# The relational layer's edge sums, by halves of the columns, beside its matrix products

**Profiler page.** One profiled execution on the slowest core, in us unless ns is written; L12 is line 12 of the kernel. 1 busy time (PEld: TensorE's weight loads), 2 busy tenths in 40 slices (PEclk: granted clock), 3 DMA queues, 4 the chain that ended last, 5 costly groups with the idle time before them and its releaser, 6 DMA issues. The chain is left out here.

```text
span 4993.9 us, 53016 instructions
## 1 busy us (share of the span) xinstructions
PE 3551.2 (71%) x15494; PEld 2430.5 (49%) x15494; DVE 2765.9 (55%) x5366; ACT 931.0 (19%) x1250; POOL 1131.3 (23%) x1098
## 2 busy tenths in 40 slices
PE   1417777440799999999929989488615788944883
PEld 1216666220677777777723334346613432344772
DVE  4039975758765565555517755735575137433542
ACT  1012200243222222222210010111111100012431
POOL 4746657000374000000004420000000037202101
PEclk8759866665899999999969999799856899956986
DMA  2037624100122222222147840100100137216663
GB/s 73 4 85 173 157 73 136 34 0 4 49 78 87 77 90 88 89 78 86 61 134 245 272 171 33 50 30 36 50 4 17 36 102 198 65 42 168 225 217 123
DMA packets 207744, 467.04 MB, mean 94 GB/s; under 512 B 51340, under 2 KB 59852, under 8 KB 207414
## 3 DMA queue, kind: packets, MB, share of 16 engines
q0 software_dynamic: 96528, 223.90, 16.0%
q1 hardware_dynamic: 111012, 240.46, 14.5%
HBM read 376.31 MB, written 87.75 MB: 93 GB/s over the span
## 5 line engine op out<-in xcount | busy, mean ns | idle before, releaser
L2165 PE MATMUL l_ps<-l_w_low,l_left_high 128*125 128x512 f32 x1600 | 662.8, 414 | 0.0
L2165 PE MATMUL l_ps<-l_w_high,l_left_high 128*125 128x512 f32 x1600 | 647.6, 405 | 8.7 <-DVE l_left_low L2186 8.7
L2165 PE MATMUL l_ps<-l_w_high,l_left_low 128*125 128x512 f32 x1600 | 652.1, 408 | 0.0
L2186 DVE TENSOR_TENSOR l_left_low<-l_XT,l_left_high 128x1000 fp32r<-128x1000 f32 x200 | 240.2, 1201 | 481.5 <-ACT l_left_high L2104 480.3
L2246 PE MATMUL l_sum_ps<-l_g,l_onehot 128*125 128x512 f32 x672 | 318.5, 612 | 106.3 <-DVE l_onehot L2239 99.4
L2165 PEld LDWEIGHTS l_ps<-l_w_low,l_left_high 128*125 128x125 f32 x1600 | 297.8, 186 | 85.0 <-issue 0.2
L2165 PEld LDWEIGHTS l_ps<-l_w_high,l_left_high 128*125 128x125 f32 x1600 | 298.2, 186 | 81.3 <-DVE l_left_low L2186 9.2
L2165 PEld LDWEIGHTS l_ps<-l_w_high,l_left_low 128*125 128x125 f32 x1600 | 298.3, 186 | 70.8
L2122 ACT ACTIVATE l_out<-l_ps 125x512 f32<-125x512 f32 x200 | 119.8, 599 | 904.1 <-PE l_ps L2165 888.2
L2246 PEld LDWEIGHTS l_sum_ps<-l_g,l_onehot 128*125 128x125 f32 x672 | 112.9, 187 | 311.5 <-DVE l_U L2252 114.5
L2252 DVE TENSOR_TENSOR l_U<-l_U,l_sum_ps 125x1024 f32 x168 | 205.1, 1221 | 78.9 <-PE l_sum_ps L2246 78.5
(11 more groups left out here) (671 smaller groups left out, 7132.6 us busy)
## 6 DMA issues: line engine op xcount, KB each, us to landing
Y<-l_out SPq DMA_DIRECT2D x200, 250.0 KB
f_w<-in_L_ffn_w_dram SPq DMA_DIRECT2D x24, 2048.0 KB, 8.2
l_w<-in_L_gnn_weight_dram SPq DMA_DIRECT2D x16, 2048.0 KB, 10.3
f_results<-f_y SPq DMA_DIRECT2D x24, 500.0 KB
X<-in_x_dram SPq DMA_DIRECT2D x2, 5000.0 KB
pair_count<-pairs_counts POOLq DMA_DIRECT2D x5, 1220.7 KB, 16.1
l_counts<-pair_count SPq DMA_DIRECT2D x10, 610.4 KB
f_b<-in_L_ffn_b_dram SPq DMA_DIRECT2D x12, 500.0 KB
```

Of the source, the lines that this page charges most:

```text
L2165: last = pe.matmul(ps[u][:, :], a, b, start=m == 0, stop=m == len(todo) - 1)
L2186: dve.tensor_tensor(left_low[:, u, :, :], XT[:, :, (i * 2 + u) * R:(i * 2 + u + 1) * R], left_high[:, u, :, :].bitcast(F32), ALU.subtract) ...
```

**Starting point.**

| what | value |
|---|---|
| median of 3 runs | 5002.9 us |
| the profiled execution, its own time | 4995.98 us |
| its span in the profile | 4993.9 us |
| TensorE matmul busy | 3551.2 us, 71% of the span |
| VectorE busy | 2765.9 us, 55% |
| ScalarE busy | 931.0 us, 19% |
| GpSimd busy | 1131.3 us, 23% |
| one-hot of the edge pass (L2239), VectorE, 168 times | 340 ns each |
| low part of the left operand (L2186), VectorE, 200 times | 1201 ns each |
| emptying a product (L2122), ScalarE, 200 times | 599 ns each |
| matmul of a product (L2165), 4800 times | 405 to 414 ns each |

**Computes.**

```python
def _L1_gnn_ref(x, edge_index, edge_type, weight, root, bias, w_gate, b_gate):
    def _rgcn(x, edge_index, edge_type, weight, root, bias):
        src, dst = (edge_index[0], edge_index[1])
        msgs = x[src]
        out = x @ root + bias
        n = x.shape[0]
        for r in range(weight.shape[0]):
            mask = (edge_type == r).astype(x.dtype)
            sums = jax.ops.segment_sum(msgs * mask[:, None], dst, num_segments=n)
            cnt = jax.ops.segment_sum(mask, dst, num_segments=n)
            mean = sums / jnp.maximum(cnt, 1.0)[:, None]
            out = out + mean @ weight[r]
        return out
    u = _rgcn(x, edge_index, edge_type, weight, root, bias)
    z = jnp.concatenate([u, x], axis=1) @ w_gate + b_gate
    h = jnp.tanh(u) * z + x * (1.0 - z)
    return h
...
x = x + _L1_gnn_ref(_layernorm(x, axis=-1), edge_index, edge_type_8, ...)
```

**Patch.** The edge sums are made by halves of the columns. The 200 products are reordered: first the left halves of the 8 relations (80 products), then the right halves (80), then root and gate (40). Beside the first 80 stand all pair counts; of their two one-hots, the one of the destination is now written to memory in the first layer and read back by GpSimd in groups of eight tiles. Beside the next 80 stand the edge sums of the left halves, beside the last 40 those of the right halves. For each half of an edge tile ScalarE scales the gathered rows into a high part, VectorE makes the one-hot by a comparison (`hot`) and the low part, TensorE multiplies both parts by the one-hot with split operands, and VectorE adds the result. The accumulator `U` now lies where `X` lay, so `X` is stored to memory at the start of the products (`kept`) and comes back in the last step, and the root product is added straight from its bank. Loops are unrolled, and weights are loaded by chunks of 128 rows. Lines taken out are seen in the functions above.

```diff
+                        for q in range(QUADS):
+                            sp.wait_ge(hot_set, q + 1)
+                            sp.dma_start(K.hot_table[:, 4 * q * R:4 * (q + 1) * R], onehot[:, q % 4, :, :].rearrange("p j s -> p (j s)")
+                                         ).then_inc(hot_out[q % 4], 16)
...
                         def mark(q):
                             if q >= 4:
                                 dve.wait_ge(hot_turned, q - 3)
+                                dve.wait_ge(hot_out[q % 4], 16 * (q // 4))
                                 dve.wait_ge(out_set, q - 3)
...
 def relational_layer(nc, K, I):
...
+        Y = [K.scratch(f"Y{v}", [NR * N, HD]) for v in range(2)]
+        kept = K.scratch("l1_kept", [N, 2 * D])
...
+        U = K.X
+        relations = [(I["L1_gnn_weight"][r], v) for v in range(2) for r in range(NR)]
+        others = [(w, v) for w in (I["L1_gnn_root"], I["L1_gnn_w_gate"][D:2 * D, :]) for v in range(2)]
+        halves = [w.rearrange("(c p) n -> p c n", p=128)[:, :, v * HD:(v + 1) * HD] for w, v in relations + others]
+        kept_rows = lambda t, c0, c1: kept[t * R:(t + 1) * R, c0:c1]
+        product_rows = lambda h, t: Y[h // NR][h % NR * N + t * R:h % NR * N + (t + 1) * R, :] if h < 2 * NR else \
+            kept_rows(t, (h - 2 * NR - 2) * HD, (h - 2 * NR - 1) * HD)
...
+            W = 4
+            XT, w = sb2("XT", [128, KC, N]), sb2("w", [128, W, HD])
+            w_high, w_low = sb2("w_high", [128, 2, KC, HD], F32R), sb2("w_low", [128, 2, KC, HD], F32R)
...

...
+            def load(sp, q):
+                h, c = divmod(q, KC)
+                if h < len(halves):
+                    if q >= W:
+                        sp.wait_ge(w_split, q - W + 1)
+                    sp.dma_start(w[:, q % W, :], halves[h][:, c, :]).then_inc(w_in[q % W], 16)
...
+            def chunk_at(n):
+                return (n // T + 1) * KC + n % T - (T - KC) if n % T >= T - KC else None
...
+            def empty(act, n):
+                u = n % 2
+                act.wait_ge(multiplied, n + 1)
+                if not is_root(n // T):
+                    if stores(n):
+                        act.wait_ge(stored[u], 16 * stores(n))
+                    act.activation(out[:, u, :], ps[u][:, :], ACT.Copy).then_inc(copied[u], 1)
...
+            def split_chunk(dve, q):
+                h, c = divmod(q, KC)
+                if h < len(halves):
+                    v = h % 2
+                    dve.wait_ge(w_in[q % W], 16 * (q // W + 1))
+                    if c == 0 and h >= 2:
+                        dve.wait_ge(multiplied, (h - 1) * T)
+                    dve.tensor_copy(w_high[:, v, c, :], w[:, q % W, :])
+                    dve.drain()
+                    dve.tensor_tensor(w_low[:, v, c, :], w[:, q % W, :], w_high[:, v, c, :].bitcast(F32), ALU.subtract
+                                      ).then_inc(w_split, 1)
...
+            def product(pe, n, between):
+                h, u, v = n // T, n % 2, n // T % 2
+                if n % T == 0:
+                    pe.wait_ge(w_split, KC * (h + 1))
+                if n >= 2:
+                    pe.wait_ge(copied[u], n // 2)
+                pe.wait_ge(left_full, n + 1)
+                todo = [(a, b) for k in range(KC)
+                        for a, b in ((left_high[:, u, k, :], w_high[:, v, k, :]),
+                                     (left_high[:, u, k, :], w_low[:, v, k, :]),
+                                     (left_low[:, u, k, :], w_high[:, v, k, :]))]
+                for m, (a, b) in enumerate(todo):
+                    last = pe.matmul(ps[u][:, :], a, b, start=m == 0, stop=m == len(todo) - 1)
+                    if m == len(todo) - 1:
+                        last.then_inc(multiplied, 1)
+                    between(m)
+            LEFT = range(0, NR * T)
...
+                ends, starts = sb3("ends", [SLOT, RING, 8, R], BF16), sb3("starts", [SLOT, PACK, WIDE], BF16)
...
+                shares = [12] * 3 + [11] * 12 + [0]
...
+                        for e in range(PASSES * OCTETS):
+                            if e >= RING:
+                                pool.wait_ge(counted[PACK - 1], 2 * (e - RING + 1))
+                            o = e % OCTETS
+                            pool.dma_start(ends[:, e % RING, :, :].rearrange("p j s -> p (j s)"),
+                                           K.hot_table[:, 8 * o * R:8 * (o + 1) * R]).then_inc(ends_in[e % RING], 16)
+                            for j in range(2 * e, min(2 * e + 2, NT)):
+                                pool.indirect_dma_start(inv_edge[:, j, :], None, K.inv_count,
+                                                        bass.IndirectOffsetOnAxis(ap=K.by_dst[:, j, CROW:CROW + 1], axis=0)
+                                                        ).then_inc(c_fetched, 16)
+                            if e >= OCTETS and o == RING:
+                                counts_to_memory(e // OCTETS - 1)
+                        counts_to_memory(PASSES - 1)
+                        pool.wait_ge(c_fetched, 16 * NT)
+                        pool.wait_ge(counts_out, 16 * PASSES)
+                    @block.sync
+                    def _(sp):
+                        sp.dma_start(kept[:, D:2 * D].rearrange("(t p) d -> p t d", p=R), K.X[:, :, :]).then_inc(x_kept, 16)
+                        for q in range(W, KC):
+                            load(sp, q)
+                        load_for(sp, 2)
+                        for n in LEFT:
+                            load_for(sp, n + 3)
+                            if n == 2 * T:
+                                sp.wait_ge(x_kept, 16)
+                                for t in range(T):
+                                    sp.dma_start(U[:, t, :], I["L1_gnn_bias"].unsqueeze(0).broadcast_to([R, D])).then_inc(bias_in, 16)
+                            store(sp, n)
...
+                        def count(p, j):
...
+                            pe.wait_ge(built[u], f + 1)
+                            if j % 8 == 0:
+                                pe.wait_ge(ends_in[e % RING], 16 * (e // RING + 1))
+                            pe.matmul(pair_ps[:, ds(b, 1), 0:WIDE].rearrange("p a c -> p (a c)"), ends[:, e % RING, j % 8, :], starts[:, u, :],
+                                      start=False, stop=False, skip_group_check=True).then_inc(counted[u], 1)
...
+                            def between(m):
+                                if m % 2 and m // 2 < shares[i]:
+                                    count(p, first[i] + m // 2)
+                            product(pe, n, between)
...
+                        def mark(p, j):
+                            f, u = p * NT // PACK + j // PACK, j % PACK
+                            if f:
+                                dve.wait_ge(counted[u], f)
+                            dve.tensor_scalar(starts[:, u, :], nodes[:, p * WIDE:(p + 1) * WIDE], rec[:, j, SRCF:SRCF + 1],
+                                              None, ALU.is_equal).then_inc(built[u], 1)
+                        dve.memset(zeros[:, :], 0.0).then_inc(zeroed, 1)
+                        for q in range(KC):
+                            split_chunk(dve, q)
+                        dve.wait_ge(numbered, 1)
+                        for n in LEFT:
+                            low(dve, n)
+                            for j in range(shares[n % PER_PASS]):
+                                mark(n // PER_PASS, first[n % PER_PASS] + j)
+                            split_for(dve, n)
...
+                GR, HR, BANKS = 4, 4, 5
...
+                g_high, g_low, hot = (sb3(n, [SLOT, HR, c], F32R) for n, c in (("g_high", HD), ("g_low", HD), ("hot", R)))
...
+                START, RIGHT = NR * T, range(NR * T, STEPS)
+                RIGHTS = NR * T
+                beside = [0] * 2 + [3] * 12 + [2] * 66 + [0] * 3 + [5] * 20 + [4] * 17
...
+                        for s in range(2 * NT):
+                            v, j = divmod(s, NT)
+                            if s == NT:
+                                for u in range(2):
+                                    pool.wait_ge(stored[u], 16 * NR * T)
+                            if s >= GR:
+                                pool.wait_ge(halved, s - GR + 1)
+                            pool.indirect_dma_start(g[:, s % GR, :], None, Y[v],
+                                                    bass.IndirectOffsetOnAxis(ap=K.by_dst[:, j, YROW:YROW + 1], axis=0)
+                                                    ).then_inc(gathered[s % GR], 16)
...
+                    @block.scalar
+                    def _(act):
+                        def prepare(s):
+                            j = s % NT
+                            if s >= HR:
+                                act.wait_ge(summed, s - HR + 1)
+                            act.wait_ge(gathered[s % GR], 16 * (s // GR + 1))
```

(113 more changed lines are left out.)

205 lines of the change are left out of this document (111 added, 94 removed).

**Predicted.** TensorE was to bound the first two product stages and VectorE the last: 1441 us together, plus 25, 20 and 45 makes 1531, 107 less; about 7 given back. Predicted 4905 us, 4850 to 4970 in 8 of 10 cases.

**Effect.** The kernel now needs 0.65% more time.

The changed kernel takes 5039.97 us (median of 4 runs, 5037.0 to 5049.46) against 5001.43 us before (4 runs, 4999.05 to 5007.81): ratio 1.0065, 95% interval 1.0049 to 1.0081. It is slower by 39 us where 98 us less than the 5003 us of before were forecast. The profiled execution is the slowest of the four, 5049.46 us with a span of 5047.3 us, and that of before took 4995.98 us with a span of 4993.9 us, so the rows of the two lie 53 us apart and not 39.

A forecast was written before the change was run, and what follows sets the result against it.

The forecast's parts named there:

- the old stage: Products with counts before the change: TensorE busy 1211 of 1212 us, then 99 us of loads and a 327 us edge pass.
- Its rate for a product and its counts: TensorE starts a 512-column matmul every 0.23 us: 5.5 us for a product of 24, 0.13 us for each count.
- the first 80 products with all counts take 549 us: Left-half products beside all pair counts: TensorE's 440 us for products plus 109 us for counts.
- an allowance of 45 us for waits in all stages: Added to the three product stages: 45 us for waits of engines coupled tile by tile through rings of four.
- X stored ahead of the second half of the first weights: Start of the products: 25 us added for storing X, 5 MB, 32 us at 158 GB/s.
- The next 80 products: Right-half products beside left edge sums: TensorE 440 + 77 = 517 us, VectorE about 450 us, just below.
- The last 40: Root and gate products beside right edge sums: TensorE 297 us, VectorE 360, so VectorE sets about 375 us.
- 1.65 us for a half tile: VectorE's price in edge sums: low part and sum 0.61 us each, one-hot at most 0.34, with waits about 1.65.
- strongest way to the other side: Right-hand stages: VectorE at 2.2 us per half tile adds 17 and 92 us, about 5012 us; slower had chance 0.08.
- The 20 us for the join: Between the two blocks of 80 products: 20 us where the last counts must land and nothing hides it.
- the 7 us for the first layer and the gate's weights: Writing one-hots in the first layer and loading the gate's weights later give back about 7 us of the gain.

**Why the prediction was wrong.**

The main cause of the outcome is the new way of making the pair counts beside the first 80 products: the destination's one-hots come from memory on GpSimd's queue, two groups of eight at a time, and the source's stand in a ring of four, so that VectorE can be at most four counts ahead. With the counts made as in the kernel before, both one-hots on VectorE in rings of eight, the kernel took 4947.17 us in place of 5039.97, that is 93 us less, and was 1.1% faster than before. With both one-hots on VectorE but in rings of four it took 5003.93 us. So in this order the way through memory is worth 36 us and the ring of four, which the change also brought, 57. A deeper ring with the table in memory kept was not run, so the shares in the other order stay open. The second cause is the order on SyncE's queue, with X (5 MB) ahead of the first weights and ten bias loads ahead of a product's store. With X and the bias also moved a tile at a time the kernel took 4882.07 us, 65 us less again. Each of the two is larger than the 39 us that the change lost.

- The forecast said that TensorE bounds the old stage and that 426 us behind it go away. That was right: the edge pass and the loads ahead of it are gone, and TensorE's rate holds. Its rate for a product and its counts, from the distance of the matmuls, was right too: 549 us for 80, and with the counts made as before and X and the bias spread they took 545.5.
- The step that failed is the term "the first 80 products with all counts take 549 us". It is a sum of TensorE's work alone, and took 668.3. It holds only while one-hots are there in time. Of the excess of 119 us, about 26 is the wait at the bias loads at product 23. The four waits behind the counts' store on GpSimd's queue are another 36 (9.5 + 9.1 + 9.3 + 8.0); with this store issued by ScalarE right behind its copy of the counts, and nothing else changed, the kernel took 5002.68 us, 37 less. How much of that is the other queue and how much the earlier moment stays open. The rest is in smaller waits and in slower work: TensorE is busy for 578.0 us with the same 2780 matmuls that take 544.3 in the stage of 545.5, partly because the granted clock is 0.50 to 0.55 for 3.5 us behind each long wait, partly not: with rings of four and the clock at 1.00 they still took 574.2.
- What the rings of four cost was in the forecast only as an allowance of 45 us for waits in all stages. With both one-hots on VectorE in rings of four, X and the bias spread, this one stage took 613.2 us; with rings of eight, 545.5, so 68 us. Four counts are 4 x 0.57 = 2.3 us of TensorE, and two things do not fit in them. VectorE splits a weight chunk in its high and low parts and makes the low part of a left operand in a row, 0.42 + 0.69 + 1.19 us in their durations, which shows as 23 us more ahead of the products' first matmuls. And TensorE's own register load, one for each four counts, takes 0.31 us in the median but up to 2.8; it shows as 35 us ahead of the counts behind it, though VectorE had their one-hots ready in 41 of the 42 waits there. The forecast did not have this load at all.
- X stored ahead of the second half of the first weights was priced at 25 us. The mechanism was right, the size was off: from the zeroing of the banks to the first product it took 48.5 us where before it was 10, and VectorE waited 38.2 us in one piece. The ten bias loads, which stand on the same queue ahead of a product's store, were not in the sum at all, though they are in the diff. Spreading both alone gained only 33 us (5006.86): TensorE's waits for one-hots from memory rose from 48.3 to 66.6 us, and the 80 products took 669.3 us, no less than in the change.
- The next 80 products were forecast as bound by TensorE at 517 us; they took 532.2, with TensorE busy for 529. Of the 66 with two half tiles each 64 take 6.50 us, where 5.5 + 2 x 0.46 = 6.4 were worked out. The twelve with three take 7.0 to 8.2 us, where the same sum gives 6.9.
- The last 40 were forecast as bound by VectorE at 375 us, with 1.65 us for a half tile. They took 413.9. (Its terms add up to 360 us, and the 15 on top have no source.) The mechanism was right, the price was 1.90 us. In the timeline VectorE's sums stand 1.9 us apart (2702.90, 2704.80, 2706.71, 2708.62):

```profile
2706.71 0.69 DVE L2344 TENSOR_TENSOR X<-X,l1s_ps 125x512 f32 x1 [0.36 <-issue]
...
2707.32 0.30 DVE L2330 TENSOR_SCALAR l1s_hot<-count,by_dst 128x125 fp32r<-128x125 f32 x1
...
2707.51 0.74 DVE L2331 SCALAR_TENSOR_TENSOR l1s_g_low<-l1s_g,l_inv_edge,l1s_g_high 128x512 fp32r<-128x512 f32 x1
...
2708.62 0.69 DVE L2344 TENSOR_TENSOR X<-X,l1s_ps 125x512 f32 x1 [0.36 <-issue]
```

  The forecast's 0.61 us came from eight subtractions in a row, where one begins before the last has ended. Here the low part takes 0.74 us, and 0.36 us pass with nothing running ahead of each sum, where the code has a drain and a register operation; which of the two costs it no run separates. 168 x 0.25 = 42 us is the miss of this stage (39). The forecast's strongest way to the other side named this kind of cost at 2.2 us a half tile, in both right-hand stages, and priced it at 17 + 92 us (its own terms give 25 for the first); it came with 39 in the last stage alone. The kernel became slower mainly by another way.
- The 20 us for the join were right (22.7). Of the 7 us for the first layer and the gate's weights, 8 or 9 show in the step to the gate alone. The profiled run is also 8.5 us late before the layer (first row of the norm at 1303.66 us), but that is not the table's: the run with the counts stored by ScalarE has the table too and is there at 1294.55, and four runs without it are there between 1293.90 and 1300.89.

Why VectorE's one-hots and the spread loads gave more together (96 us, 4943.65) than apart (36 + 33) fits the same numbers. A group of eight one-hots covers 8 x 0.57 = 4.6 us of TensorE and lands 3.2 us after its issue in the median, so a ring of two groups filled from memory has little slack, and other transfers meet it. A ring filled by VectorE does not depend on the DMA queues.

**What to carry to other kernels.**

Work that moves beside a stage that is bound by one engine is priced twice: what it takes of that engine, and whether each of its operands is ready in time. For the second, compare the cover of the ring (its depth times the pitch of the consumer) with the longest thing that the producer does in between, with the time from issue to landing, and with the longest thing that the consumer itself has to do ahead of its next step, such as a register load. Taking 236 us of one-hots from an engine that was not the bottleneck gained nothing: with them back on VectorE the kernel was 36 us faster, and with the ring as deep as before another 57. Read the issue order on each DMA queue as a schedule: a 5 MB transfer ahead of the 256 KB chunks that the first product needs cost 38 us here.

**What the runs showed of the hardware that was not expected.**

After each of the four waits of 8.0 to 9.5 us TensorE had a granted clock of 0.50 to 0.55 in the next 3.5 us, so such a wait costs more than itself. Busy time by stretch, kernel after, around the 9.5 us wait (the clock is the third number from the end):

```profile
1490.00:1503.00 13.00, 12.18 (x61) 8.15 (x59) 9.59 (x26) 2.62 (x4) 7.06 (x8) 1.00 0.37 116
1503.20:1512.50 9.30, 0.00 (x0) 0.00 (x0) 0.00 (x0) 0.24 (x1) 1.87 (x2) 0.68 0.39 123
1512.50:1516.00 3.50, 3.44 (x11) 2.54 (x11) 0.87 (x3) 0.00 (x0) 0.00 (x0) 0.50 0.04 15
1516.00:1520.00 4.00, 4.00 (x21) 3.01 (x20) 2.23 (x7) 0.00 (x0) 0.58 (x2) 0.90 0.00 0
```

The granted clock goes from 1.00 (2.4 GHz) down to 0.50 (1.2 GHz) in 1512.5 to 1516.0 us, with 11 matmuls in 3.5 us, and then 21 in 4 us. The product with this wait took 19.1 us. The same product took 7.8 us where ScalarE stores the counts, 11.3 less, of which the wait is 9.5.

The second thing is how far a small load can be put off: a load of 250 KB that lands in 3.2 us in the median took some 15 us when it was issued 2 us behind a store of 1.2 MB on the same queue, and some 8 us when the store was issued 8 us ahead of it on another.

The third is the spread of a register load on TensorE: 0.30 us at the least, 0.31 in the median, but 2.8 us at the longest of 210, and 60 of them over 1 us.
